# Layers 1 and 2 in pairs of chunks, with picked rows prepared in sets of two

## The chip, the cores and the metric

The kernel runs on one core of one Trainium2 chip. The metric is the device time of one execution in microseconds. Engines are called by their short names: PE (TensorE), DVE (VectorE), ACT (ScalarE), POOL (GpSimd), SP (SyncE).

## The reference

Four layers of a graph network on 12,500 nodes of 48 features and 200,000 edges, sorted by their destination. Each layer normalizes the node rows, forms a message per edge from the row of its source (and, in layers 0 and 3, of its destination and its own features, through a small network), and reduces the messages over each destination: a sum in layers 0, 1 and 3, a maximum in layer 2. Layer 1 weights the source rows by a softmax over the edges of a destination.

```python
    def _L1_gnn_ref(soft_label, e, src, dst):
...
        a = ex / seg_sum[dst]
        msg = soft_label[src] * a[:, None]
        rst = jax.ops.segment_sum(msg, dst, num_segments=N)
        return jax.nn.elu(rst)
...
    def _L2_gnn_ref(h, theta_w, theta_b, phi_w, phi_b, src, dst):
...
        phi_all = h @ phi_w.T + phi_b
        diff = h[dst] - h[src]
        e = diff @ theta_w.T + theta_b + phi_all[src]
        out = jax.ops.segment_max(e, dst, num_segments=N_NODES)
...
    h = jnp.maximum(_layernorm(x, axis=-1), 0.0)
    x = x + _L1_gnn_ref(h, edge_weight1, src, dst)
    h = jnp.maximum(_layernorm(x, axis=-1), 0.0)
    x = x + _L2_gnn_ref(h, L2_gnn_theta_w, L2_gnn_theta_b, L2_gnn_phi_w, L2_gnn_phi_b, src, dst)
```

## The kernel before

Nodes are padded to 12,544, 98 blocks on each of 128 partitions; edges to 200,704, cut into 392 chunks of 512. Everything is unrolled, and each engine's instructions stand in one fixed order; semaphores join them. A ring of 8 slots holds the chunks in flight.

In layers 1 and 2 (the "streamed" ones) a chunk is four blocks of 128 source rows in G4. POOL fetches a block by one indirect DMA (L582), four for an even chunk and three for an odd one. The fourth block of each odd chunk, a "pick", is not fetched: the node rows lie in SBUF too, and PE picks them. There are 196 picks a layer. For each, DVE's mark_nodes (L1068) compares a row of node numbers with the group numbers and so makes 7 one-hot matrices; PE's sum_picks (L786 to L804) multiplies each with 14 blocks of node rows, in two matmuls of 343 columns (layer 1: 7 blocks of 49) or 336 (layer 2), and adds the 7 groups up in two banks; each matmul stands in the trace as two passes, each a weight load and a matmul. DVE then multiplies the 14 blocks by a 0/1 row (pick, L1083, called the choose below) and reduces them to one (L1090), into the slot. One-hot matrices have a ring of four, sums a ring of two.

The rest of the chunk's work on DVE: turn_in (L1103) transposes the four blocks into PSUM, scan_streams (L1122) runs two scans of 128 columns, turn_out (L1131) transposes the result back to O, and SP stores it. In layer 1, ACT multiplies the rows by their weights first (L720). DVE takes these stages with fixed lags: marks at 0, choose and reduce at 4, turn-in at 5, scan at 6, turn-out at 7. DVE's own results are waited for by semaphores, too.

Who waits for whom around the change: PE waits for a pick's one-hot matrices (onehot_made) and for the choose two picks before (pick_chosen); DVE's choose waits for PE (pick_summed); POOL may gather chunk n when chunk n - 8 has been turned in (turned_in); SP loads masks (L427) after scans and the rows of node numbers (L438) after marks. Between layers there is a node phase of gathers (L596), normalization on DVE and the store of the new table. Layers 0 and 3 take another path through PE.

The wait that frees POOL's slots:

```python
                    if n >= RING:
                        pool.wait_ge((transposed if l in MLP else turned_in)[l], n - (RING - 1))
```

## Time and profile before

| | |
|---|---|
| median of 3 runs | 10002.39 us (10001.24 to 10016.04) |
| the profiled execution | 10004.11 us, of which the span 10002.8 us |
| mean granted TensorE clock | 0.784 |
| streaming of layer 0 | 0 to 2611 us (with the setup) |
| streaming of layer 1 | 2761 to 4921 us |
| streaming of layer 2 | 5091 to 7244 us |
| layer 3 | 7528 to 9820 us |
| busy, whole span | PE 71%, PE weight loads 48%, DVE 48%, POOL 62%, ACT 20% |

Between the stretches lie the node phases. "Busy" counts an engine's instructions, without the issue of a DMA. A row of the timeline tells in brackets for how long the engine had stood idle before the instruction, and what released it; "remote" is a semaphore whose sender the trace doesn't show, and "issue" an idle time without any wait that the trace shows.

### The profile page before, as it was taken

The numbers are of one execution on the slowest core, as the hardware profiler recorded it, in microseconds if no ns is written. First come the engines' busy times: TensorE is split into PE (matmuls) and PEld (weight loads), VectorE is DVE, ScalarE is ACT, GpSimd is POOL, SyncE is SP. The second block draws the span as 40 slices with busy tenths as digits, with TensorE's granted clock in tenths as the row PEclk, the third lists the DMA queues.
The fourth block names the chain that finished last, engine by engine and source line by source line (L and its number), as shares of the span: only waits on it lengthen the run. The fifth ranks groups of instructions, "written<-read, shape, count | busy, mean of one in ns | idle before, by whom it ended". The sixth has DMA issues, their size and how long they took to land. (4 is left out here: it accounts for less than half of the span.)

```text
span 10002.8 us, 78917 instructions
## 1 busy us (share of the span) xinstructions
PE 7077.9 (71%) x22904; PEld 4769.0 (48%) x22904; DVE 4810.7 (48%) x7063; ACT 1962.4 (20%) x4698; POOL 6234.5 (62%) x6577
## 2 busy tenths in 40 slices
PE   0466666767378888888668888888706888888883
PEld 0355555555245455554345555555404555555552
DVE  5244444444445555555655555555543444444443
ACT  4122222222111111111210000000002333333331
POOL 6666666666556666666555666656576666666665
PEclk9866666666588888888778888888856887888886
DMA  7344333333222222222212222222213333333332
GB/s 255 71 85 85 83 86 86 85 85 85 56 54 58 57 61 57 61 57 61 48 43 51 54 51 54 54 51 51 53 30 69 78 80 78 79 78 78 80 79 48
DMA packets 1036651, 703.90 MB, mean 70 GB/s; under 512 B 598899, under 2 KB 943845, under 8 KB 1036101
## 3 DMA queue, kind: packets, MB, share of 16 engines
q1 hardware_dynamic: 808400, 481.97, 17.6%
q0 software_dynamic: 211728, 174.66, 12.3%
q10 hardware_dynamic: 16100, 42.23, 1.1%
q8 instruction: 194, 3.18, 0.1%
q14 instruction: 229, 1.87, 0.1%
HBM read 460.42 MB, written 237.79 MB: 70 GB/s over the span
## 5 line engine op out<-in xcount | busy, mean ns | idle before, releaser
L582 POOL DMA_INDIRECT G<-table,idx x3136 | 2958.7, 943 | 1623.4 <-issue 863.3
L582 POOL DMA_INDIRECT G<-table,e_dst x2744 | 2588.8, 943 | 1711.1 <-DVE pT L1103 850.5
L1033 DVE TENSOR_TENSOR_SCAN K<-mask_f,K,pT 48x512 f32<-48x512 bf16 x784 | 1008.1, 1286 | 2668.9 <-remote 1568.4
L854 PEld LDWEIGHTS pRows<-w,S 128*128 128x128 f32 x6272 | 1602.8, 328 | 567.9 <-issue 524.6
L854 PE MATMUL pRows<-w,S 128*128 128x48 f32 x6272 | 1459.0, 388 | 0.4 <-DVE S L1045 0.4
L800 PE MATMUL pRows<-h,K 128*128 128x343 f32 x2744 | 901.9, 479 | 336.5 <-issue 320.4
L823 PE MATMUL pT<-ident,G 128*112 128x128 f32 x3136 | 662.0, 351 | 643.9 <-DMA G<-first_rows 349.1
L800 PE MATMUL pRows<-e_all,K 128*128 128x336 f32 x2744 | 906.4, 480 | 218.8 <-issue 203.5
L800 PE MATMUL pOdd<-h,K 128*128 128x343 f32 x2744 | 897.3, 477 | 190.2 <-issue 162.6
L823 PEld LDWEIGHTS pT<-ident,G 128*112 128x112 f32 x3136 | 554.5, 196 | 957.3 <-issue 666.1
L800 PE MATMUL pOdd<-e_all,K 128*128 128x336 f32 x2744 | 890.2, 474 | 162.3 <-issue 153.2
L800 PEld LDWEIGHTS pRows<-h,K 128*128 128x128 f32 x2744 | 545.9, 200 | 678.7 <-issue 439.5
L835 PE MATMUL pEven<-K,w 128*128 128x512 f32 (+1 forms) x784 | 602.6, 862 | 348.3 <-DVE S L1045 333.5
L835 PE MATMUL pOdd<-K,w 128*128 128x512 f32 (+1 forms) x784 | 608.6, 870 | 339.3 <-DVE S L1045 316.2
L800 PEld LDWEIGHTS pRows<-e_all,K 128*128 128x128 f32 x2744 | 556.7, 204 | 555.2 <-issue 337.9
L800 PEld LDWEIGHTS pOdd<-h,K 128*128 128x128 f32 x2744 | 545.0, 200 | 530.1 <-issue 289.8
L800 PEld LDWEIGHTS pOdd<-e_all,K 128*128 128x128 f32 x2744 | 546.5, 201 | 490.3 <-issue 271.5
L720 ACT ACTIVATE G<-G,ex 128x49 f32<-128x49 f32 x1568 | 376.8, 324 | 1783.0 <-DVE G L1090 1386.2
L1083 DVE TENSOR_TENSOR H<-pOdd,e_halves 128x686 f32<-128x686 f32 (+1 forms) x196 | 168.3, 859 | 1058.0 <-remote 859.3
L1122 DVE TENSOR_TENSOR_SCAN S<-mask_f,S,pT 128x128 f32<-128x128 f32 (+1 forms) x1568 | 635.2, 445 | 0.0
L1083 DVE TENSOR_TENSOR H<-pRows,e_halves 128x686 f32<-128x686 f32 (+1 forms) x196 | 168.3, 859 | 914.5 <-remote 769.6
L693 ACT ACTIVATE K<-pT 48x512 f32<-48x512 f32 x784 | 459.6, 586 | 582.8 <-PE pT L823 249.2
(166 smaller groups left out, 6216.7 us busy)
## 6 DMA issues: line engine op xcount, KB each, us to landing
mask_f<-same_row SPq DMA_DIRECT2D x392, 256.0 KB
prefix<-O SPq DMA_DIRECT2D x392, 256.0 KB
G<-first_rows SPq DMA_DIRECT2D x784, 96.0 KB
prefix<-O SPq DMA_DIRECT2D x392, 192.0 KB
G<-table,idx POOLq DMA_INDIRECT x3136
G<-table,e_dst POOLq DMA_INDIRECT x2744
first_rows<-zeros ACTq DMA_DIRECT2D x14, 2688.0 KB
K<-in_ea_dram SPq DMA_DIRECT2D x588, 64.0 KB
```

Source lines behind the costliest of these rows:

```text
L582: pool.indirect_dma_start(rows[:, slot, j, 0:widths[l]], None, table[l], bass.IndirectOffsetOnAxis(ap=at[:, n, j:j + 1], axis=0))\
L693: act.activation(K[0:D, c.slot, :], pT[c.slot % 2][0:D, :], ACT.Copy).then_inc(src_copied[l], 1)
L720: last = act.activation(g, g, ACT.Copy, scale=ex[:, c.n, j:j + 1])
L800: last = pe.matmul(pick_sum[i % 2][:, k, 0:HALF_SPAN * widths[l]], onehot[:, i % PICK_RING, g, :], node_rows[:, first:first + HALF_SPAN, : ...
L823: last = pe.transpose(o[0:rows_T, :, j], G[:, c.slot, j, 0:rows_T], ident[:, :])
L835: pe.matmul(pH1[c.slot % 2][:, :], w[0:k, :], K[0:k, c.slot, :], start=True, stop=True)\
L854: last = pe.matmul(o, s[:, :, j], (w2_0 if l == 0 else w3_3)[:, :], start=True, stop=True)
L1033: dve.tensor_tensor_scan(K[r, c.slot, :], mask_of(c, r), pT[c.slot % 2][r, :], K[r, (c.slot - 1) % RING, CHUNK - 1:CHUNK], ALU.mult, ALU.add)\
L1083: dve.tensor_tensor(made.rearrange("p (k b d) -> p k b d", k=2, d=w), pick_sum[s][:, :, 0:HALF_SPAN * w].rearrange("p k (b d) -> p k b d", ...
L1122: dve.tensor_tensor_scan(S[:, c.slot % 4, half], mask, pT[c.slot % 2][:, half], S[:, (c.slot - 1) % 4, half.stop - 1:half.stop], op0, op1)\
```

## The change

Layers 1 and 2 go by duos (two chunks), and picks by sets of two; a set belongs to two duos. A one-hot group has ten blocks instead of fourteen divided into two halves, so a pick takes ten matmuls, nine of 490 columns and one of 392 (480 and 384 in layer 2). The one-hot matrices have four buffers (three in K, one in spare room of G), the sums four banks. Per set there is one wait and one signal on either side (sets_marked, sets_summed). In a set's step DVE does both chooses and then both marks of the set after next; the reduces (place) follow in the next step. Turn-in, scan and turn-out take two chunks each, the scans 256 columns; most waits of DVE on its own results go, and `scanned` counts duos. POOL's slots are freed by the scan of the duo and no more by the turn-in of the chunk. ACT weights by duos. SP loads a half's masks in one transfer and stores four chunks at once. The marks of layer 1's first two sets are made at the end of layer 0, and PE sums these two sets within the node phase, group by group as h_made comes; in layer 2 the first two sets are marked at its start. At the start of both layers DVE places both first sets before it turns anything in. Orders of layers 0 and 3 are as before.

DVE in the middle of layer 1, before: one pick and the chunk that follows it (mark, choose, reduce, turn-in, two scans, which stand there as SCALAR_TENSOR_TENSOR, turn-out).

```order
L1068 TENSOR_TENSOR K<-mask_f,pEven 128x896 [waits pick_summed1,pick_row_in0]
L1083 TENSOR_TENSOR H<-pOdd,e_halves 128x686 [waits picked1,pick_summed1]
L1090 TENSOR_REDUCE G<-H 128x49 [waits turned_in1,pick_chosen1]
L1103 STREAM_TRANSPOSE pT<-G 128x256 [waits scanned1,weighted1]
L1122 SCALAR_TENSOR_TENSOR S<-mask_f,S,pT 128x128 [waits turned_out1,scanned1,turned_in1]
L1122 SCALAR_TENSOR_TENSOR S<-mask_f,S,pT 128x128
L1131 STREAM_TRANSPOSE O<-S 128x2x4x32 [waits rows_stored2,scanned1]
```

The same after: from the wait for one set's sum to the scans that follow.

```order
L1124 TENSOR_TENSOR H<-pRows,e_halves 128x490 [waits sets_summed1]
L1124 TENSOR_TENSOR H<-pRows,e_halves 128x490
L1112 TENSOR_TENSOR K<-mask_f,pEven 128x1280 [waits pick_row_in0]
L1112 TENSOR_TENSOR K<-mask_f,pEven 128x1280
L1188 STREAM_TRANSPOSE O<-S 128x2x4x32 [waits half_stored0,scanned1]
L1188 STREAM_TRANSPOSE O<-S 128x2x4x32
L1138 TENSOR_REDUCE G<-H 128x49 [waits sets_marked1]
L1138 TENSOR_REDUCE G<-H 128x49
L1163 STREAM_TRANSPOSE pT<-G 128x2x128 [waits weighted1]
L1163 STREAM_TRANSPOSE pT<-G 128x2x128
L1178 SCALAR_TENSOR_TENSOR S<-mask_f,S,pT 128x256 x2
```

Two chooses and two marks now stand together behind one wait, and turn-out, reduces, turn-in and scan behind these.

PE in layer 1, before: three picks; h are the node rows, K the one-hot matrices, pRows and pOdd the sums.

```order
L800 MATMUL pOdd<-h,K 128x343 [waits pick_chosen1,onehot_made1]
L800 MATMUL pOdd<-h,K 128x343 x13
L800 MATMUL pRows<-h,K 128x343 [waits pick_chosen1,onehot_made1]
L800 MATMUL pRows<-h,K 128x343 x13
L800 MATMUL pOdd<-h,K 128x343 [waits pick_chosen1,onehot_made1]
L800 MATMUL pOdd<-h,K 128x343 x13
```

After: one set and the beginning of the next (G is the spare one-hot buffer).

```order
L827 MATMUL pRows<-h,K 128x490 [waits sets_marked1]
L827 MATMUL pRows<-h,K 128x490 x17
L827 MATMUL pRows<-h,K 128x392 x2
L827 MATMUL pOdd<-h,K 128x490 [waits sets_marked1]
L827 MATMUL pOdd<-h,G 128x490
L827 MATMUL pOdd<-h,K 128x490
```

Each wait is now followed by twenty matmuls of two picks, where fourteen of one followed.

POOL at the start of layer 1, before: the gathers of eight chunks, and of the two after them.

```order
L582 DMA G<-table,e_dst 128x49 [waits G4_zeroed,idx4_in,h_stored1]
L582 DMA G<-table,e_dst 128x49 x27
L582 DMA G<-table,e_dst 128x49 [waits turned_in1]
L582 DMA G<-table,e_dst 128x49 x3
L582 DMA G<-table,e_dst 128x49 [waits turned_in1]
L582 DMA G<-table,e_dst 128x49 x2
```

After:

```order
L610 DMA G<-table,e_dst 128x49 [waits G4_zeroed,idx4_in,h_stored1]
L610 DMA G<-table,e_dst 128x49 x27
L610 DMA G<-table,e_dst 128x49 [waits scanned1]
L610 DMA G<-table,e_dst 128x49 x6
L610 DMA G<-table,e_dst 128x49 [waits scanned1]
L610 DMA G<-table,e_dst 128x49 x6
```

A wait comes for each pair of chunks, on the scan's signal.

The diff, cut to its core:

```diff
-PICK_GROUPS = 7
+PICK_SPAN = 10
 PICK_SLOTS = (1, 3, 5, 7)
 PICK_COLUMN = TJ - 1
-PICK_AHEAD = 5
-PICK_RING = 4
+PICKS_IN_SET = 2
...
+def in_steps(stages, count):
+    for step in range(count + max(lag for lag, _ in stages)):
+        for lag, stage in stages:
+            if lag <= step < count + lag:
+                stage(step - lag)
...
+    SPAN = PICK_SPAN
+    PICK_GROUPS = -(-B // SPAN)
+    SETS = NP // PICKS_IN_SET
...
+        K_all = K[:, :, :].rearrange("p a n -> p (a n)")
+        onehot = [K_all[:, i * PICK_GROUPS * P:(i + 1) * PICK_GROUPS * P].rearrange("p (g n) -> p g n", n=P)
+                  for i in range(3)]
+        onehot.append(G[:, :, :, :].rearrange("p a b c -> p (a b c)")[:, RING * TJ * WIDE:RING * TJ * WIDE + PICK_GROUPS * P]
+                      .rearrange("p (g n) -> p g n", n=P))
...
+        pick_sum = pO + [pH1[1], pH2[1]]
...
+                def load_masks(half, l=l):
+                    if half >= HALVES:
                         return
...
+                    if half >= 2:
+                        sp.wait_ge(scanned[l], CH // 2 * (half - 1))
                     cols = CH * QUAD * TJ
...
+                    mrow, rows = (decay_row, mask_f) if l == 1 else (restart_row, mask_h)
+                    by_stream = mrow.rearrange("(a e) -> a e", a=QUADS)[:, half * cols:(half + 1) * cols]
+                    sp.dma_start(rows[:, 2 * (half % 2), 0:cols],
+                                 by_stream.rearrange("a (o e) -> a o e", o=1).to_broadcast([QUADS, QUAD, cols]))\
+                      .then_inc(stream_mask_in[half % 2], 16)
...
+                    sp.wait_ge(turned_out[l], half + 1)
+                    first = half % 2 * CH
+                    sp.dma_start(rows_view[half * CH:(half + 1) * CH, :, :].rearrange("c p w -> p c w"),
+                                 O[:, first:first + CH, 0:TJ * WIDE]).then_inc(half_stored[half % 2], 16)
...
+                    sp.wait_ge(pick_stored, 16)
+                    sp.wait_ge(scanned[0], NCH)
+                    for half in range(2):
+                        load_pick_rows(half, 1)
...
-                    if n >= RING:
-                        pool.wait_ge((transposed if l in MLP else turned_in)[l], n - (RING - 1))
+                    if l in MLP and n >= RING:
+                        pool.wait_ge(transposed[l], n - (RING - 1))
+                    if l in STREAMED and n >= RING and n % 2 == 0:
+                        pool.wait_ge(scanned[l], (n - RING) // 2 + 1)
...
+                    for n in (2 * d, 2 * d + 1):
+                        act.wait_ge(gathered[n % RING], gathered_by(l, Chunk(0, n)))
+                    if d == 0:
                         act.wait_ge(ex_turned, 1)
...
+                    if d < 4:
+                        act.wait_ge(first_sets_picked[l], d // 2 + 1)
+                    else:
+                        act.wait_ge(scanned[l], d // 2 * 2 - 2)
...
+            def add_picks(l, picks, g):
+                first, stop = g * SPAN, min((g + 1) * SPAN, B)
+                for i in picks:
+                    last = pe.matmul(pick_sum[i % 4][:, 0:(stop - first) * widths[l]], onehot[i % 4][:, g, :],
+                                     (h if l == 1 else hq)[:, first:stop, :].rearrange("p b d -> p (b d)"),
+                                     start=g == 0, stop=g == PICK_GROUPS - 1)
+                return last
             def sum_picks(l):
+                first_sets = 2 if l == 1 else 0
                 if l == 1:
-                    pe.wait_ge(h_made[1], NQ)
+                    pe.wait_ge(sets_marked[l], 2)
+                    for g in range(PICK_GROUPS):
+                        pe.wait_ge(h_made[1], -(-min((g + 1) * SPAN, B) // NODE_BLOCKS))
+                        last = add_picks(l, range(2 * PICKS_IN_SET), g)
+                    last.then_inc(sets_summed[l], 2)
                 else:
                     pe.wait_ge(hq_copied, 4 * NQ)
...
+                for k in range(first_sets, SETS):
+                    pe.wait_ge(sets_marked[l], k + 1)
                     for g in range(PICK_GROUPS):
...
+                        last = add_picks(l, range(k * PICKS_IN_SET, (k + 1) * PICKS_IN_SET), g)
+                    last.then_inc(sets_summed[l], 1)
...
+                def choose_and_mark(k, l=l):
+                    w = widths[l]
+                    dve.wait_ge(sets_summed[l], k + 1)
+                    for i in range(PICKS_IN_SET):
+                        pick = k * PICKS_IN_SET + i
+                        last = dve.tensor_tensor(chosen_rows[i][:, 0:SPAN * w].rearrange("p (b d) -> p b d", d=w),
+                                                 pick_sum[pick % 4][:, 0:SPAN * w].rearrange("p (b d) -> p b d", d=w),
+                                                 chosen_part[:, pick, :].rearrange("p (b o) -> p b o", o=1)
+                                                 .to_broadcast([P, SPAN, w]), ALU.mult)
+                    if k + 2 < SETS:
+                        last = mark_set(k + 2)
+                    last.then_inc(sets_marked[l], 1)
+                def place(k, l=l):
+                    w = widths[l]
+                    dve.wait_ge(sets_marked[l], k + 3)
+                    for i in range(PICKS_IN_SET):
+                        slot = PICK_SLOTS[(k * PICKS_IN_SET + i) % len(PICK_SLOTS)]
+                        last = dve.tensor_reduce(G4[:, slot, PICK_COLUMN, 0:w],
+                                                 chosen_rows[i][:, 0:SPAN * w].rearrange("p (b d) -> p d b", d=w),
+                                                 AX, ALU.add)
+                    return last
+                def place_next(d):
+                    if d % 2 == 0 and d >= 2 and d // 2 + 1 < SETS:
+                        place(d // 2 + 1)
+                def choose_next(d):
+                    if d % 2 == 1 and d // 2 + 2 < SETS:
+                        choose_and_mark(d // 2 + 2)
+                def turn_in(d, l=l):
+                    if l == 2 and d < 4:
+                        dve.wait_ge(first_sets_picked[l], d // 2 + 1)
                     if l == 1:
-                        dve.wait_ge(weighted[l], c.n + 1)
+                        dve.wait_ge(weighted[l], d + 1)
                     else:
...
+                        for n in (2 * d, 2 * d + 1):
+                            dve.wait_ge(gathered[n % RING], gathered_by(l, Chunk(0, n)))
+                    for i in range(2):
+                        last = dve.transpose(by_half(pT[d % 2][:, :], i),
+                                             by_row(G4[:, (2 * d + i) % RING, :, :].rearrange("p j w -> p (j w)")))
...
+                def scan_streams(d, l=l):
+                    half = d // 2
+                    if d % 2 == 0:
+                        dve.wait_ge(stream_mask_in[half % 2], ((l - 1) * TURNS + half // 2 + 1) * 16)
+                    cols = 2 * QUAD * TJ
+                    mask = (mask_f if l == 1 else mask_h)[:, 2 * (half % 2), d % 2 * cols:(d % 2 + 1) * cols]
                     op0, op1 = (ALU.add, ALU.max) if l == 2 else (ALU.mult, ALU.add)
                     for fb in range(2):
...
+                        at = slice(fb * cols, (fb + 1) * cols)
+                        last = dve.tensor_tensor_scan(S_duo[:, d % 2, at], mask, pT[d % 2][:, at],
+                                                      S_duo[:, (d - 1) % 2, at.stop - 1:at.stop], op0, op1)
+                    last.then_inc(scanned[l], 1)
+                def turn_out(d, l=l):
+                    dve.wait_ge(scanned[l], d + 1)
+                    if d % 2 == 0 and d >= 4:
+                        dve.wait_ge(half_stored[d // 2 % 2], ((l - 1) * TURNS + d // 4) * 16)
+                    for i in range(2):
+                        last = dve.transpose(by_row(O[:, (2 * d + i) % RING, 0:W4]), by_half(S_duo[:, d % 2, 0:CHUNK], i))
+                    if d % 2 == 1:
+                        last.then_inc(turned_out[l], 1)
+                def first_sets(l=l):
+                    for k in range(2):
+                        choose_and_mark(k)
+                        place(k).then_inc(first_sets_picked[l], 1)
+                        dve.wait_ge(first_sets_picked[l], k + 1)
...
+                    for k in range(2):
+                        mark_set(k).then_inc(sets_marked[l], 1)
                 if l in STREAMED:
...
+                    first_sets()
...
                 stages = {0: [(0, spread_dst), (2, scan)],
-                          1: [(0, mark_nodes), (PICK_AHEAD - 1, pick), (PICK_AHEAD, turn_in),
-                              (PICK_AHEAD + 1, scan_streams), (PICK_AHEAD + 2, turn_out)],
-                          2: [(0, mark_nodes), (PICK_AHEAD - 1, pick), (PICK_AHEAD, turn_in),
-                              (PICK_AHEAD + 1, scan_streams), (PICK_AHEAD + 2, turn_out)],
+                          1: [(2, turn_out), (0, place_next), (0, turn_in), (1, scan_streams), (0, choose_next)],
+                          2: [(2, turn_out), (0, place_next), (0, turn_in), (1, scan_streams), (0, choose_next)],
                           3: [(0, spread_dst), (2, scan)]}[l]
-                pipeline(dve, stages, TURNS, 1)
+                if l in MLP:
+                    pipeline(dve, stages, TURNS, 1)
+                else:
+                    in_steps(stages, DUOS)
...
+                    dve.wait_ge(pick_stored, 16)
+                    link(dve.tensor_copy(span_id, pick_id[:, SPAN:SPAN + PICK_GROUPS]))
+                    for k in range(2):
+                        mark_set(k, 1).then_inc(sets_marked[1], 1)
                     dve.memset(G4.rearrange("p a j w -> p (a j w)"), 0.0).then_inc(G4_zeroed, 1)
```

## Rows read from the trace of the kernel before

**Rows 1.** The stretches: us, busy us (instructions) of each engine, granted clock, DMA share, GB/s

```profile
2761.00:4921.00 2160.00, 1773.33 (x5488) 1090.82 (x5488) 1165.25 (x2156) 378.10 (x1569) 1294.30 (x1372) 0.89 0.27 58
...
5091.00:7244.00 2153.00, 1767.82 (x5488) 1103.17 (x5488) 1156.62 (x2156) 0.00 (x0) 1294.44 (x1372) 0.88 0.24 52
```

**Rows 2.** Layer 1, groups by line: names, shapes, count | busy us, mean ns | idle before

```profile
L582 POOL DMA_INDIRECT G<-table,e_dst x1372 | 1294.3, 943 | 852.1 <-DVE pT L1103 438.9 <-issue 403.7 <-DMA table<-h 9.5
...
L1122 DVE TENSOR_TENSOR_SCAN S<-mask_f,S,pT 128x128 f32<-128x128 f32 x784 | 317.5, 444 | 0.0
L1090 DVE TENSOR_REDUCE G<-H 128x49 f32<-128x686 f32 x196 | 259.5, 1324 | 6.7
L1068 DVE TENSOR_TENSOR K<-mask_f,pEven 128x896 f32<-128x896 f32 x196 | 205.4, 1049 | 3.7 <-DMA mask_f<-pick_row 3.7
L1103 DVE STREAM_TRANSPOSE pT<-G 128x256 f32<-128x256 f32 x392 | 169.9, 433 | 0.9 <-issue 0.8
L1131 DVE STREAM_TRANSPOSE O<-S 128x256 f32<-128x256 f32 x392 | 164.1, 419 | 0.0
L1083 DVE TENSOR_TENSOR H<-pRows,e_halves 128x686 f32<-128x686 f32 x98 | 84.9, 866 | 489.1 <-remote 402.8 <-PE pOdd L800 72.2 <-issue 13.4
```

**Rows 3.** Timeline in layer 1: start us, us, engine, line, operation [idle before <-releaser]

```profile
4835.26 8.33 PE L800 MATMUL pRows<-h,K 128*128 128x343 f32 x28 [0.51 <-DVE H L1083]
...
4837.11 0.94 POOL L582 DMA_INDIRECT G<-table,e_dst  x1 [5.67 <-DVE pT L1103]
...
4843.43 8.25 PE L800 MATMUL pOdd<-h,K 128*128 128x343 f32 x28
...
4846.13 0.85 DVE L1083 TENSOR_TENSOR H<-pRows,e_halves 128x686 f32<-128x686 f32 x1
...
4851.52 2.76 PE L800 MATMUL pRows<-h,K 128*128 128x343 f32 x9
...
4858.44 0.73 PE L800 MATMUL pRows<-h,K 128*128 128x343 f32 x1 [2.35 <-issue]
...
4862.08 0.94 POOL L582 DMA_INDIRECT G<-table,e_dst  x1 [0.30 <-issue]
...
4866.98 0.87 DVE L1083 TENSOR_TENSOR H<-pOdd,e_halves 128x686 f32<-128x686 f32 x1 [14.87 <-remote]
...
4869.84 0.94 POOL L582 DMA_INDIRECT G<-table,e_dst  x1 [6.81 <-DVE pT L1103]
...
4871.31 8.25 PE L800 MATMUL pOdd<-h,K 128*128 128x343 f32 x28
...
4886.06 0.95 POOL L582 DMA_INDIRECT G<-table,e_dst  x1 [0.30 <-issue]
4886.90 0.87 DVE L1083 TENSOR_TENSOR H<-pOdd,e_halves 128x686 f32<-128x686 f32 x1 [7.99 <-remote]
...
4889.78 0.94 POOL L582 DMA_INDIRECT G<-table,e_dst  x1 [2.77 <-issue]
```

**Rows 4.** The waits of layer 1: us in total, times, longest us

```profile
DVE H L1083 <- remote: 770.4, 64, 28.2
...
POOL G L582 <- DVE pT L1103: 438.9, 75, 8.8
```

**Rows 5.** Timeline where the layers begin, DVE and POOL

```profile
2623.52 1.81 DVE L1153 STREAM_TRANSPOSE ex<-e_w 128x1568 f32<-128x1568 f32 x1 [10.34 <-DMA e_w<-ex_row]
...
2761.31 0.94 POOL L582 DMA_INDIRECT G<-table,e_dst  x1 [9.54 <-DMA table<-h]
...
2813.47 0.94 POOL L582 DMA_INDIRECT G<-table,e_dst  x1 [8.78 <-DVE pT L1103]
...
5090.92 0.94 POOL L582 DMA_INDIRECT G<-table,e_dst  x1 [25.65 <-DMA table<-e_all]
...
5143.13 0.94 POOL L582 DMA_INDIRECT G<-table,e_dst  x1 [8.83 <-DVE pT L1103]
```

**Rows 6.** The page's part 3, DMA queues: packets, MB, share of 16 engines

```profile
q8 instruction: 194, 3.18, 0.1%
```

More of the change, by code:

```diff
@@ L115, in build @@
     NCH = E // CHUNK
+    DUOS = NCH // 2
+    HALVES = NCH // CH
     NQ = B // NODE_BLOCKS
@@ L341, in build @@
         rows_stored = per_pair("rows_stored")
+        half_stored = [sem(f"half_stored{i}") for i in range(2)]
         KROWS = {0: 128, 3: 112}
@@ L412, in _ @@
                 rows_view = prefix[l].rearrange("(n p j) d -> n p (j d)", p=P, j=TJ)
-                def load_masks(c, l=l):
-                    if c.slot % CH:
+                def load_masks(half, l=l):
+                    if half >= HALVES:
                         return
-                    half = c.slot // CH
-                    if not (c.fixed and c.n < RING):
-                        sp.wait_ge(scanned[l], 2 * (c.n - CH))
-                    mrow = decay_row if l == 1 else restart_row
+                    if half >= 2:
+                        sp.wait_ge(scanned[l], CH // 2 * (half - 1))
@@ L422, in load_masks @@
                     cols = CH * QUAD * TJ
-                    for a in range(QUADS):
-                        qs = slice(a * QUAD, (a + 1) * QUAD)
-                        mdst = mask_f[qs, 2 * half, 0:cols] if l == 1 else mask_h[qs, 2 * half, 0:cols]
-                        edges = bass.ds(c.n * (QUAD * TJ) + a * STREAM, cols)
-                        sp.dma_start(mdst, mrow[edges].rearrange("(o n) -> o n", o=1).to_broadcast([QUAD, cols]))\
-                          .then_inc(stream_mask_in[half], 16)
@@ L501, in _ @@
                 if l == 0:
+                    sp.wait_ge(pick_stored, 16)
+                    sp.wait_ge(scanned[0], NCH)
+                    for half in range(2):
+                        load_pick_rows(half, 1)
                     sp.wait_ge(ex_stored, 32)
@@ L520, in _ @@
             sp.wait_ge(out_stored, 16 * NQ)
-            for pair in range(PAIRS):
-                sp.wait_ge(rows_stored[pair], 16 * TURNS * 4)
+            for stored in rows_stored + half_stored:
+                sp.wait_ge(stored, 16 * TURNS * 2)
             for l in (0, 1, 3):
@@ L586, in _ @@
                     pool.wait_ge(places_made, 2)
-                for pair in range(PAIRS):
-                    pool.wait_ge(rows_stored[pair], 16 * TURNS * (l + 1))
+                layers_stored = 1 if l < 2 else 2
+                if l in MLP:
+                    for stored in rows_stored:
+                        pool.wait_ge(stored, 16 * TURNS * layers_stored)
+                else:
+                    for stored in half_stored:
+                        pool.wait_ge(stored, 16 * TURNS * layers_stored)
                 v = l + 1
@@ L725, in copy_rows @@
                     if c.at_pair_start and not (c.fixed and c.n < RING):
-                        act.wait_ge(rows_stored[c.pair], (l * TURNS + c.turn) * 16)
+                        act.wait_ge(rows_stored[c.pair], ((0 if l == 0 else TURNS) + c.turn) * 16)
                     W = TJ * widths[l]
```

212 lines of the change are left out of this document (77 added, 135 removed).

## Prediction

> **What bounds the kernel now.** I read the stretches first, then the groups of instructions by line, then the timeline of layer 1, last the waits. The change touches layers 1 and 2, which take 2160 and 2153 us, and in neither is any engine full: POOL is busy for 1294 us, PE for 1773, DVE for 1165 of layer 1 [rows 1]. POOL's own floor is higher than its busy time: a gather takes 0.943 us [rows 2], but in a run of them 21 start from 4837.11 to 4862.08, 1.25 us apart [rows 3], and 1372 x 1.25 = 1715 us. So some 445 us a layer go to no engine's own work; 1.574 us pass for each gather (2160 / 1372) instead of 1.25.
>
> The timeline shows where. POOL gathers in bursts. One runs from 4837.11 to 4863.02 (21 gathers), then POOL stands for 6.81 us; the next has 14 gathers, until 4887.00, then 2.77 us [rows 3]. During a burst PE's results reach DVE late. PE ends a pick at about 4843.5 and DVE multiplies it at 4846.13, with no idle time ahead of that; PE ends the next at about 4851.5, and DVE, which has nothing else to do, starts only at 4866.98, after 14.87 us put down to "remote", 3.96 us after POOL's last gather ended. The same in the second burst: a pick that ends at about 4879.5 is taken up at 4886.90, 0.1 us before the last gather's end [rows 3]. PE suffers too: after nine more pairs of the third pick single matmuls follow 2 us and more apart [rows 3]. The layer's sums agree: DVE's product waits 770 us for "remote", and POOL 439 us for DVE's turn-in, which frees its slots [rows 4].
>
> What separates a sum that is heard from one that isn't is the amount that PE issued since the burst began. A pick is 28 pairs of weight load and matmul in 8.25 us. When the first sum of the burst ends PE has issued some 22 pairs in the burst, and it is heard; at 50 pairs it isn't, and in the second burst it isn't at 33 [rows 3]. The crawl begins near 59. So a sum that ends up to about 22 pairs into a burst comes in time, one from 33 on waits for the burst's end, and in between the rows do not say. I take this as the mechanism, inferred from these places; the trace gives no name to the queue.
>
> **What the change does to the engines' own work.** POOL: nothing; 14 gathers for a set of two picks, 17.5 us. PE: ten matmuls of 490 columns in place of fourteen of 343, so the same 4802 columns a pick: 16.5 us a set, and 40 pairs in place of 56. DVE's chooses shrink from 0.866 to 0.62 us (490/686), the reduces from 1.324 to 0.95, the marks grow from 1.05 to 1.50 (1280/896); the transposes keep 0.43 and 0.42 us each [rows 2], and two scans of 256 cost at most what four of 128 do now, 4 x 0.445 = 1.8, and taken as 1.5. That is 1.24 + 3.0 + 1.9 + 1.7 + 3.0 + 1.7 = 12.5 us a set. All three are below or near POOL's 17.5 us, as they were before: the layer's time is set by how long bursts and gaps are, so this is what I work out.
>
> **The gap.** Today one sum, once heard, frees slots after a choose, a reduce and a turn-in: 2.88 us from 4886.90 to 4889.78 [rows 3]. Afterwards a slot is freed by the scan of a duo, and between the wait for a set and that scan stand both chooses (1.24), both marks of the set after next (3.0), the turn-out of an older duo (0.84), both reduces (1.9), a turn-in (0.85) and the scan (1.5): 9.3 us, and 0.3 until POOL starts. Everything queued behind DVE's wait for sets_summed waits with it, POOL behind that. When the sum is heard has two ends: 0.1 us before the last gather's end and 3.96 us after it [rows 3]. The gap is then 9.5 to 13.6 us, against 2.8 and 6.8 today. I take the middle, 11.5.
>
> **The burst.** Each set lets DVE release 14 gathers. At a burst's end PE has usually finished one set and is in the next one, already marked, so DVE gets that set and soon the other: 28 gathers. The set after is marked 4.2 us after the first choose and the burst starts 5.4 us later. If PE goes straight on with it, 13 of its 40 pairs lie ahead of the burst and it ends at pair 27, in the undecided band; if PE still sums the set between, it ends beyond pair 40 and is late. So bursts are of 28, or, when both sets were finished in the gap, of 42:
> 28 gathers: 28 x 1.25 + 11.5 = 46.5 us, 1.661 a gather, 2279 us a layer;
> 42 gathers: 52.5 + 11.5 = 64.0 us, 1.524 a gather, 2091 us a layer.
> I take two of 28 for one of 42, since with PE's crawl in the long burst two finished sets are the rarer case: 157.0 us for 98 gathers, 1.602, so 2198 us: +38 us in layer 1 and +45 in layer 2. For the bounds: only 28 and the longest gap give 48.6 / 28 = 1.736 and 2381 us, +221 and +228; only 42 and the middle gap give -69 and -62.
>
> **The ends of the layers.** Layer 1 begins with 35 gathers, from 2761.31 until 8.78 us before 2813.47 [rows 5]. The two sets that PE now sums during the node phase let DVE start earlier, but the third set's 40 pairs all end within POOL's first burst, which again holds 35 gathers (eight chunks and one duo freed by the first scan); heard 3.96 us after 2804.69, and 9.6 later POOL resumes at 2818.2: +5 us, where an on-time signal would give a gain of some 35. Layer 2 has no sums ahead: DVE wants two whole sets (80 pairs) before it turns in anything, so the first burst is 28 gathers, until 5090.92 + 35 = 5125.9; PE then needs some 16 pairs more (7 to 13 us), and choose, mark, reduce, turn-in and scan follow. That is near the 5143.13 of now with seven gathers fewer [rows 5], 11 us, and up to 8 us later: +15.
> The four marks at the end of layer 0 (4 x 1.50 = 6.0 us) and the load of their rows stand where DVE waited 10.34 us for the edge weights [rows 5]: taken as nothing, at most 6 us without that cover. SP's masks in one transfer instead of four, its wider stores and the few small setup operations of under 0.5 us have queues that stand idle; nothing, either way by 1 us. Layers 0 and 3 keep their orders.
>
> **Sum.** The profiled run took 10004.1 us (span 10002.8), 1.7 above the median. 10004.1 + 38 + 45 + 5 + 15 = 10,107, so 10,105 in terms of the median.
>
> **A rule beside it.** The instruction queue carried 194 packets and 3.18 MB, 16.4 KB each [rows 6]; PE's crawl is not lined up with anything in that view. The Trainium skill, Runtime: NRT & Kernel Launch, section Instruction fetch mechanics, says that each engine's next block of 256 instructions (16 KiB) is fetched while the current one runs and that this is hidden. The block size agrees with the trace; a hidden fetch would mean that the number of PE's instructions in a burst is no cause, and the second rival below would follow.
>
> **Rivals.** (1) Faster, the bursts grow: 27 pairs into a burst is still heard, or PE gets enough done in the longer gap. With 42 throughout the sum is 10004 - 69 - 62 + 20 = 9,893; with 56 (70.0 + 11.5 = 81.5, 1.455 a gather, 1997 us a layer) 9,705. For it: PE issues 20 pairs a pick instead of 28 and one signal per set. Against: a set holds 40 pairs, and 33 were already too many. (2) Much faster: the lateness does not come with PE's instructions at all but with the fine hand-over of one pick at a time, which goes; then POOL's floor holds, 2 x 1715 in place of 4313, and some 9,140. Against: DVE stands at one signal while PE has ended its work 15 us before [rows 3], and that signal stays. (3) No change: longer bursts pay just for the longer gaps. One of 28 for two of 42 gives 174.5 / 112 = 1.558, 2138 us: 10004 - 22 - 15 + 20 = 9,987. (4) My forecast, slower: the release behind marks, reduces and scan lengthens every gap by some 5 to 7 us while a set of 40 pairs isn't heard in a burst. It decides as soon as more than about half of the bursts hold 28.
>
> **How the numbers follow.** Slower (forecast and its bounds, 10,025 to 10,300 for most of it): 0.50. Rival 3: 0.13. Rival 1: 0.31. Rival 2: 0.06. The likeliest single time is 10,105. The range leaves out rival 2 and the worst bound: 9,700 (bursts of 56) to 10,300 (about all of 28 with the middle gap, 10004 + 119 + 126 + 20 = 10,269, and a little for the gap). About 0.2%, 20 us, is what a measurement of this kernel can tell from no change: faster 0.37, same 0.13, slower 0.50.
>
> **What would show it.** In the timeline of layer 1: runs of 28 and 42 gathers, and POOL's idle time before a run's first at 9.5 to 13.6 us, put down to the scan. In the waits: DVE's product after "remote" for over 10 us at a time, about 50 to 70 times a layer. PE's pairs near 0.41 us apart early in a run (8.25 / 20), and crawling late in it. The step on the burst is wrong if DVE takes up a set within 2 us of PE's end while POOL gathers; the step on the gap if the marks or the scan don't stand between. The whole is wrong if POOL runs without gaps of over 3 us: then it is rival 2.

## The result: slower by 2.8%, and the profile after

The changed kernel takes 10287.11 us (median of 8 runs, 10269.77 to 10305.53), the kernel before 10003.67 (8 runs): a ratio of 1.0278, interval 1.0265 to 1.0291. I had forecast 10,105. The direction held and the time lies inside the range; the loss is 2.8 times what I forecast. The profiled execution took 10276.97 us, its span 10275.8.

Where the 273.0 us of span went is read from the first gathers of the layers (POOL's timeline, where the streaming begins and after its first run of gathers):

```profile
2761.45 0.94 POOL L610 DMA_INDIRECT G<-table,e_dst  x1 [9.21 <-DMA table<-h]
...
2819.53 0.95 POOL L610 DMA_INDIRECT G<-table,e_dst  x1 [14.62 <-DVE S L1178]
...
5234.65 0.95 POOL L610 DMA_INDIRECT G<-table,e_dst  x1 [25.66 <-DMA table<-e_all]
...
5290.33 0.95 POOL L610 DMA_INDIRECT G<-table,e_dst  x1 [20.96 <-DVE S L1178]
```

Layer 1 starts when it did [rows 5]. From there to layer 2's first gather 2473.2 us pass, 2329.6 before: +143.6. From layer 2's first gather to layer 3's it is 2561.8 (5234.65 to 7796.48) against 2428.7 (5090.92 to 7519.57): +133.2. The rest gives 4 back. The streaming itself, from a layer's first gather to its last, grew by more, by 156.5 and 151.8 us; from there to the next layer's first gather 12.9 and 18.6 us less pass than before.

The groups of layer 1 by line, which answer to [rows 2]:

```profile
L610 POOL DMA_INDIRECT G<-table,e_dst x1372 | 1297.6, 946 | 1005.0 <-DVE S L1178 592.1 <-issue 403.7 <-DMA table<-h 9.2
...
L1178 DVE TENSOR_TENSOR_SCAN S<-mask_f,S,pT 128x256 f32<-128x256 f32 x392 | 263.3, 711 | 0.0
L1112 DVE TENSOR_TENSOR K<-mask_f,pEven 128x1280 f32<-128x1280 f32 x144 | 208.9, 1479 | 3.2 <-issue 3.2
...
L1138 DVE TENSOR_REDUCE G<-H 128x49 f32<-128x490 f32 x196 | 179.7, 957 | 0.1
...
L1124 DVE TENSOR_TENSOR H<-pRows,e_halves 128x490 f32<-128x490 f32 x98 | 60.6, 660 | 550.1 <-remote 515.3 <-PE pRows L827 16.1 <-issue 14.1
```

POOL's and DVE's own times are as worked out (chooses 0.66 us for 0.62, marks 1.48 for 1.50, reduces 0.957 for 0.95, scans 0.71 for 0.75). POOL's idle time behind DVE rose from 439 to 592 us, and it now ends with the scan. The waits of layer 1, then of layer 2 (us in total, times, longest), against [rows 4]:

```profile
DVE H L1124 <- remote: 1109.6, 53, 28.4
...
POOL G L610 <- DVE S L1178: 592.1, 48, 16.3
```

```profile
DVE H L1124 <- remote: 1100.4, 51, 32.2
...
POOL G L610 <- DVE S L1178: 576.2, 41, 21.0
```

One run of gathers and the gap behind it, layer 1, in the timeline; it answers to [rows 3]:

```profile
4072.48 0.95 POOL L610 DMA_INDIRECT G<-table,e_dst  x1 [13.62 <-DVE S L1178]
...
4091.20 8.81 PE L827 MATMUL pRows<-h,K 128*128 128x490 f32 x21
...
4102.25 0.57 PE L827 MATMUL pRows<-h,K 128*128 128x490 f32 x1 [2.23 <-issue]
...
4106.24 0.95 POOL L610 DMA_INDIRECT G<-table,e_dst  x1 [0.31 <-issue]
...
4112.11 1.24 DVE L1124 TENSOR_TENSOR H<-pOdd,e_halves 128x490 f32<-128x490 f32 x2 [25.63 <-remote]
4113.27 1.48 DVE L1112 TENSOR_TENSOR K<-mask_f,pEven 128x1280 f32<-128x1280 f32 x1
...
4116.75 1.84 DVE L1138 TENSOR_REDUCE G<-H 128x49 f32<-128x490 f32 x2
4118.50 0.78 DVE L1163 STREAM_TRANSPOSE pT<-G 128x256 f32<-128x256 f32 x2
4119.18 1.34 DVE L1178 TENSOR_TENSOR_SCAN S<-mask_f,S,pT 128x256 f32<-128x256 f32 x2
...
4120.80 0.95 POOL L610 DMA_INDIRECT G<-table,e_dst  x1 [13.61 <-DVE S L1178]
```

28 gathers, until 4107.19. The set in pOdd was ended by PE at 4091.2; DVE takes it up at 4112.11, 4.92 us after POOL has stopped, and POOL goes on 8.69 us later. Counted in the timeline, layer 1 has 35 runs of 28, 6 of 42, 5 of 14 and two of 35; layer 2 has 23 of 28, 17 of 42 and two of 7. Taking all runs of a length together, the median time from POOL's last gather to DVE's choose is 3.9 us after 21 gathers (kernel before), 5.0 and 4.9 after 28 (layers 1 and 2), 5.9 after 35, 7.6 and 7.5 after 42. The five runs of 14 follow a pause of under 3.3 us, and after them the median is 5.4 us, so the run's own length doesn't set it alone. A run of 42 ends like this:

```profile
3133.37 0.94 POOL L610 DMA_INDIRECT G<-table,e_dst  x1 [0.30 <-issue]
...
3141.92 1.24 DVE L1124 TENSOR_TENSOR H<-pRows,e_halves 128x490 f32<-128x490 f32 x2 [28.40 <-remote]
...
3150.62 0.94 POOL L610 DMA_INDIRECT G<-table,e_dst  x1 [16.31 <-DVE S L1178]
```

The trace also records the signals themselves, the semaphores' updates (not all of them), and these tell who is late. In layers 1 and 2 of the changed kernel DVE starts its choose 0.02 us (median) after a late signal of PE was recorded, so DVE isn't held back; its marks take 1.48 us in the runs as in the gaps. The signals of DVE and ACT are recorded 0.01 us after the instruction's end (medians), and none of 696 is 5 us late. Only PE's are, and by degrees, as one sorts the sums that end within a run by how many pairs PE had issued since its start. In the kernel before 77 of 81 with up to 24 pairs are signalled within 1 us; 58 with 25 to 39 pairs are late by 5.6 us in the median, and 45 of these arrive while POOL still gathers; all 83 with 40 pairs and more arrive after the run. In the changed kernel the 26 with 30 to 39 pairs are 2.6 to 21.9 us late, 23 of them still within the run, and 71 of 73 with 40 and more arrive after it.

### The profile page after: what moved, and what is told of

Its sections match the earlier page's. It is cut to its first block, busy times and chain, and to the rows that moved or that the text cites. A ratio compares the mean times of both kernels' runs of the same rounds, so it can differ in the third digit from the quotient of the medians.

```text
span 10275.8 us, 67788 instructions
## 1 busy us (share of the span) xinstructions
PE 7123.3 (69%) x19768; PEld 4172.2 (41%) x19768; DVE 4661.4 (45%) x6284; ACT 1965.1 (19%) x4698; POOL 6251.9 (61%) x6577
## 4 chain that ended last, share of the span: by engine, by line
PE 44%; issue 13%; another core or an unknown queue 8%; POOL 3%; DVE 3%; ACT 2%; DMA 0%; ACTq 0%; DVEq 0%; POOLq 0%; SPq 0%
PE pRows L827 16%; PE pOdd L827 16%; PE pRows L897 3%; PE pEven L885 3%; POOL R L629 2%; PE pOdd L885 2%; PE pT L866 2%; PE pOdd L878 1%; PE pEven L878 1%; ACT H L736 1%; POOL first_rows L571 1%; POOL G L610 0%; DVE S L1178 0%; ACT K L726 0%
## 5 line engine op out<-in xcount | busy, mean ns | idle before, releaser
L827 PE MATMUL pRows<-h,K 128*128 128x490 f32 (+1 forms) x1960 | 930.5, 622 | 352.3 <-issue 267.9
L827 PE MATMUL pRows<-e_all,K 128*128 128x480 f32 (+1 forms) x1960 | 870.1, 594 | 228.6 <-issue 221.2
L827 PEld LDWEIGHTS pRows<-h,K 128*128 128x128 f32 x1960 | 402.4, 206 | 869.2 <-issue 784.5
L827 PEld LDWEIGHTS pRows<-e_all,K 128*128 128x128 f32 x1960 | 393.4, 201 | 698.1 <-issue 677.3
L1124 DVE TENSOR_TENSOR H<-pRows,e_halves 128x490 f32<-128x490 f32 (+1 forms) x196 | 120.3, 655 | 1187.7 <-remote 1129.9
L827 PE MATMUL pOdd<-e_all,G 128*128 128x480 f32 x980 | 518.2, 604 | 139.1 <-issue 138.9
L827 PE MATMUL pOdd<-e_all,K 128*128 128x480 f32 x980 | 517.7, 604 | 130.6 <-issue 130.6
L827 PE MATMUL pOdd<-h,K 128*128 128x490 f32 x980 | 525.8, 613 | 118.2 <-issue 118.2
L827 PE MATMUL pOdd<-h,G 128*128 128x490 f32 x980 | 519.5, 606 | 120.2 <-issue 120.1
L765 ACT ACTIVATE O<-pRows 128x192 f32<-128x192 f32 x784 | 256.4, 327 | 1604.0 <-remote 1190.7
```

The costliest lines, as they stand in the source:

```text
L765: act.activation(O[:, c.slot, 0:W], pO[c.slot % 2][:, 0:W], ACT.Copy).then_inc(rows_copied[l], 1)
L827: last = pe.matmul(pick_sum[i % 4][:, 0:(stop - first) * widths[l]], onehot[i % 4][:, g, :], (h if l == 1 else hq)[:, first:stop, :].rearr ...
L1124: last = dve.tensor_tensor(chosen_rows[i][:, 0:SPAN * w].rearrange("p (b d) -> p b d", d=w), pick_sum[pick % 4][:, 0:SPAN * w].rearrange(" ...
```

## The experiments

"Theory" is: sums that PE ends late in a run, counted in PE's pairs, reach DVE only when POOL pauses; a gap is that lateness plus DVE's chain ahead of the release. The runs were made on several chips, on which the kernel before took 9,928 to 10,009 us, so ratios to the kernel before on the same chip are compared. By the signals above, "only when POOL pauses" is too strong between 25 and 39 pairs.

**The chain ahead of the release.** Marks moved behind the scan:

```diff
-                    if k + 2 < SETS:
-                        last = mark_set(k + 2)
-                    last.then_inc(sets_marked[l], 1)
+                    last.then_inc(sets_chosen[l], 1)
+                def mark_after(k, l=l):
+                    if k + 2 < SETS:
+                        mark_set(k + 2).then_inc(sets_marked[l], 1)
...
-(1, scan_streams), (0, choose_next)]
+(1, scan_streams), (0, mark_next), (0, choose_next)]
```

> The changed kernel, but DVE marks the set after next behind the reduces, turn-in and scan, no longer between the chooses and these. My theory: the gap shrinks by the two marks, 2.9 us, from 13.7 to 10.8 after 28 gathers; the next set is marked 4.6 us later, so the runs of 42 go to 28. 34.8 + 10.8 = 45.6 us per 28, 1.63 a gather, 2234 us a layer: about 10,170. Rival: the marks are what PE waits for, so marking later costs as much as it gives: 10,290 or slower.

Measured 10135.76 us, ratio 1.0125 (1.0108 to 1.0142). 47 of layer 1's 48 runs with a gap behind them and 44 of layer 2's 48 hold 28 gathers, with gaps of 10.92 and 10.59 us on average: both as expected. The time is 34 us under the expected 10,170.

```profile
DVE H L1125 <- remote: 2254.3, 98, 32.2
...
POOL G L611 <- DVE S L1187: 1034.2, 98, 21.3
```

98 waits of 10.6 us in both layers, about one behind each run; the lateness itself is unmoved (medians 5.05 and 4.95 us after 28).

Slots freed by the turn-in:

```diff
-                        pool.wait_ge(scanned[l], (n - RING) // 2 + 1)
+                        pool.wait_ge(turned_in[l], max((n - RING) // 2, 1))
```

> The changed kernel, but POOL's slots are freed by the turn-in of a duo, as in the kernel before, and not by its scan. My theory: each gap starts a new run 1.4 us earlier (the scan), 49 + 44 gaps: about 10,155. Rival: POOL runs only as far ahead as DVE lets it anyway, the next release is late by as much: 10,287.

Ratio 1.0182 (1.0165 to 1.0199): 0.96 points less than the changed kernel's, some 96 us. The sign and most of the size are the theory's (1.4 us in each of some 93 gaps is 1.3 points). After runs of 42 gaps are 14.81 and 14.68 us instead of 16.28 and 15.89.

Both together:

> The changed kernel with the marks behind the scan and the release by the turn-in, without a pause: DVE's chain ahead of the release is two chooses, a turn-out, two reduces and a turn-in, 4.4 us in place of 8.7. If a gap is the time until the sum is heard plus this chain: 4.9 + 4.4 + 0.3 = 9.6 us after runs of 28 (no runs of 42), 34.7 + 9.6 = 44.3 us per 28, 2171 us a layer; ratio to before 1.0278 less 0.023, about 1.005. Rival: what one takes out of the chain the sum's lateness takes back, since PE then has less time in the gap: runs of 14 among those of 28, ratio 1.013 or more.

Ratio 1.0037 (1.0023 to 1.0051). 47 and 48 runs of 28, mean gaps 9.56 and 9.65 us (medians 9.56 and 9.42): in the median a lateness of 4.93 and 4.85 plus 4.64 and 4.57 from the choose to POOL. So a gap is the sum of the two terms, and the lateness doesn't take back what the chain gives. Taking 4.1 us out of the chain gives back 2.4 of the 2.8 points; the kernel is then still slower than the one before, by about a third of a point.

**Pairs or time.** PE sums half the groups:

```diff
-                    for g in range(PICK_GROUPS):
+                    for g in range(PICK_GROUPS // 2):
```

> The changed kernel, but from the third set of a layer on PE adds up only five of the ten groups, so the picked rows are partly missing from the result: 20 pairs of weight load and matmul a set, and 8.25 us. If the number of PE's pairs in a run decides (heard up to some 25 to 30): runs of 56 gathers and more, about 1.50 us a gather or less, 2,060 us a layer or less, under 9,830. If the time since the run's start decides (heard up to some 12 us): the set marked some 12 us after the run's start is late whatever it holds, runs of 42 with gaps of 16, 1.62 a gather, 10,200. If only PE's and DVE's own chain decides: PE 8 us less per wait, some 98 waits in both layers, 9,500.

Ratio 0.9908 (0.9888 to 0.9927), 9916 us; 23 of the 25 runs with a gap behind them in each layer hold 56 gathers, which only the count of pairs had expected; a chain of PE and DVE alone would have given 9,500. Gaps are 17.50 and 15.20 us, longer than I assumed, so the time stayed above 9,830. The lateness is 8.8 us in layer 1, but 6.7 in layer 2, less than the 7.5 after 42 gathers in the changed kernel: the length of the run alone doesn't give it.

16 matmuls of one column more:

```diff
+                    if pad and 0 < g < PICK_GROUPS - 1:
+                        pe.matmul(pick_sum[i % 4][:, 0:1], onehot[i % 4][:, g, :], zeros[:, 0:1],
+                                  start=False, stop=False)
```

> The changed kernel; from the third set of a layer on PE gets 16 more matmuls a set, each of one column of zeros: 72 pairs a set in place of 40, at perhaps 3 us more. If PE's number of pairs in a run of gathers decides: no set that is marked in the gap can be heard in the run that follows, the runs of 42 go, PE crawls earlier, and the two sets of a run of 28 are no more finished in time: 10,500 or more. If the time since the run's start decides, or PE's own time: the 3 us lie beside POOL's 17.5 us a set, and the time stays within 10,290 to 10,400.

Ratio 1.0807 (1.0785 to 1.0828), 10736 us. The small matmuls cost 3.6 us a set directly (0.22 us a padded group in the timeline), so 20 us a set, 1960 us a layer; a layer takes 2539. The time is as the count of pairs had it. No run of 42 is left: 49 of 14 and 23 of 28 in layer 1. The waits of both layers:

```profile
POOL G L610 <- DVE S L1181: 1674.9, 149, 36.0
...
DVE H L1127 <- PE pOdd L827: 1080.0, 61, 30.1
DVE H L1127 <- PE pRows L827: 1072.0, 58, 34.4
DVE H L1127 <- remote: 498.3, 38, 25.9
```

DVE now waits for a PE that itself crawls. Where the crawl begins tells count and time apart: in the kernel before (runs of 21) at a median of 62 matmuls and 17.6 us into the run, in the changed kernel (28) at 66 and 26.4 us, with the added matmuls (28) at 72 and 19.4 us. The counts (layer 1, the one-column matmuls counted) lie within 16%, the times 50% apart. With half the groups the crawl begins at 71 and 72 matmuls, but 48 and 43 us into the run.

For the signals the count reads otherwise. Of 66 sums that end with 40 to 51 pairs in a run here, 24 are signalled within 1 us and 57 within the run, though some half of the pairs have one column; in the changed kernel none of 73 with 40 and more came at once. So for a signal a one-column pair counts for much less than a wide one, and the theory fails there where it counts all pairs alike. The time since the run's start is not what counts either: of the sums that end between 8 and 14 us into a run the kernel before (24 to 41 pairs) signals 3 of 61 within 1 us, and the kernel before with groups of ten (below, 19 to 21 pairs) 25 of 25. Whether it is the wide pairs or their columns that count these runs don't tell.

**Pauses of POOL.** POOL waits for its own last gather after every 14:

```diff
                             .then_inc(gathered[slot], 16)
+                    if l in STREAMED and n % CH == CH - 1:
+                        pool.wait_ge(gathered[slot], gathered_by(l, Chunk(0, n)))
```

> The changed kernel, but in layers 1 and 2 POOL waits after every 14 gathers until the last of them has landed, before it issues the next. My theory: a sum that PE ends late in a run of POOL's gathers reaches DVE only after that run has ended, and the longer the run, the later (4.9 us after 28 gathers, 7.6 after 42, with 21 in the kernel before 4.0, with 14 about nothing). Short pauses then let every sum through: 14 gathers x 1.25 + some 2.5 us of landing = 20 us a set, 98 x 20 = 1960 us a layer against some 2290, so about 9,620 us. Rival: the gaps are the chain of PE and DVE itself (16.5 us of sums, 8.7 of DVE behind them), and POOL's run has no part in it; then a pause of POOL gains nothing, and the time stays at 10,290 or goes up, by up to 2.5 x 196 = 490 us.

Ratio 0.9998 (0.9987 to 1.001): a wait added to POOL takes back the whole loss, 2.8 points. The rival had no gain, so POOL's runs do have a part; but 9,620 was far off. Waits in layer 1, then in layer 2:

```profile
DVE H L1126 <- remote: 27.2, 1, 27.2
...
POOL G L610 <- DVE S L1180: 12.7, 2, 12.4
```

```profile
DVE H L1126 <- remote: 746.7, 38, 30.0
POOL G L610 <- DVE S L1180: 304.3, 52, 13.9
```

In layer 1 one late sum is left of 53, but a pause is 4.76 us, not 2.5. In layer 2 most pauses are 1.5 to 2 us, and sums are late again.

The same pause in the kernel before:

> The kernel before, with the same wait of POOL after every 14 gathers in layers 1 and 2. My theory: no gap of 6.8 us after runs of 21, some 20 us per 14 gathers, 1960 us a layer against 2155: about 9,610 us. Rival: the gaps come from the chain of PE and DVE, which is untouched: 10,004 or more.

Ratio 0.9931 (0.9915 to 0.9948), a gain, but a sixth of what I expected: DVE still waits 1295 us for remote there, 123 times, and its gaps are 3.4 and 3.1 us on average.

Pause, late marks and release by the turn-in in one:

> The changed kernel with three things: POOL's pause after 14 gathers, marks behind the scan, release by the turn-in. My theory: with the pause of 4.7 us that layer 1 showed no sum is late there and the two others gain nothing, 2150 us; in layer 2, where the pause was 1.7 us and sums were late 38 times, each such gap shrinks by 4.3 us: 10,014 less 160, about 9,850. Rival: the later marks make PE start later and cost as much: 10,014.

Ratio 0.9826 (0.9777 to 0.9875; three executions of 9724 to 9732 us, one of 9822), about the 1.6 points expected, but from the other layer: layer 1 took 1980 us from first to last gather (pauses of 3.07 us; products wait for remote for 1.9 us in all), layer 2 2084 (53 late sums, 869 us). With a memset behind the pause in layer 2:

```diff
+                        if l == 2:
+                            pool.memset(e_w[:, :], 0.0).then_inc(idled, 1)
+                            pool.wait_ge(idled, n // CH + 1)
```

> As the combined kernel, but in layer 2 POOL's pause after 14 gathers is longer by a memset on POOL of 128 x 1568 elements, some 1.4 us and a little for its wait: some 3.2 to 3.5 us instead of 1.7. My theory: a pause of some 3 us (what layer 1 had) is enough for every sum to be heard, so the gaps of 4.1 us on average become 3.4, no product waits for remote for over 10 us, and layer 2 takes some 98 x 20.6 = 2020 us instead of 2084: ratio to before about 0.976. Rival: late sums in layer 2 have another cause than the short pause; then the memset only adds, about 98 x 1.5 = 150 us, ratio 0.997.

Ratio 0.9938 (0.9922 to 0.9955). In layer 2 one product still waits for remote, 9.1 us, and no other, as expected, but pauses are 4.62 us, not 3.4, and the layer takes 2134 us. In layer 1, whose code is that of the run before, a third of the pauses are now 1.5 to 2 us, and there are 57 late sums (934 us). So the same pause was of another length in another run, which was also on another chip; what sets it isn't shown, and a pause made of a landing is not under control. The last kernel uses two memsets instead:

```diff
-                        pool.wait_ge(gathered[slot], gathered_by(l, Chunk(0, n)))
+                        for size in (EC, 1000):
+                            idles[0] += 1
+                            pool.memset(e_w[:, 0:size], 0.0).then_inc(idled, 1)
+                            pool.wait_ge(idled, idles[0])
```

> As the changed kernel with the marks behind the scan and the release by the turn-in, and in layers 1 and 2 POOL does two memsets after every 14 gathers (1568 and 1000 elements a partition, each waited for), some 2.9 us between two runs of gathers, without waiting for a landing. My theory: it is the length of POOL's pause that lets sums be heard, and in the runs so far layers whose pauses were mostly 2.5 us and more had no late sum, those with 1.5 to 2 us had 50 to 60: so no late sums in either layer, 17.2 + 2.9 = 20.1 us per 14 gathers, 1970 to 2000 us a layer in place of 2136 and 2127; ratio to before about 0.972. Rival: the landing that the pause waited for is what matters (its transfers must be gone): late sums again, 50 and more in each layer, ratio 0.99 or more.

9687.63 us, ratio 0.9757 (0.9744 to 0.977): the fastest version, 2.4% under the kernel before and 5.1% under the changed one. The layers take 2030 and 1997 us. Beside the run with the same two changes and no pause (1.0037) the pauses are worth 2.8 points. The time is the theory's within 0.4 of a point; the reason given for it is not (both layers):

```profile
DVE H L1135 <- remote: 1569.5, 132, 23.2
...
POOL G L614 <- DVE pT L1182: 133.3, 23, 8.3
```

Sums are still late 132 times, but POOL stands behind DVE for 133 us instead of 1168: of the 131 between a layer's first and last gather 102 are taken up while POOL gathers and 29 in a pause, mostly before POOL's slots are used up. "No late sums" was wrong as the reason; the late sums are the rival's (66 in each layer), the time isn't. Whether a pause of 2.7 us is too short or a landing is needed for sums to be in time stays open: the only layers with next to none late had pauses of 3.1 us and more on average, all of them with a landing.

**One part alone.** The kernel before with groups of ten:

```diff
-                        for k in range(2):
-                            first = g * SPAN + k * HALF_SPAN
-                            last = pe.matmul(pick_sum[i % 2][:, k, 0:HALF_SPAN * widths[l]],
+                        first, stop = g * SPAN, min((g + 1) * SPAN, B)
+                        last = pe.matmul(pick_sum[i % 2][:, 0, 0:(stop - first) * widths[l]],
```

> The kernel before with one part of the change, the groups of ten: a pick is 20 pairs in place of 28, in one bank; chunk by chunk, order and releases as before. My theory: with fewer pairs a pick one more sum is heard in a run, so runs of 21 to 28 with gaps of some 7 us, at most 1.55 us a gather, 2130 us a layer or less: 9,950 or less. Rival: the groups of ten are what costs (marks 0.45 us longer): 10,004 or more.

Ratio 0.9903 (0.9887 to 0.992). All but one or two runs of each layer hold 21 gathers, with gaps of 5.94 and 5.85 us, where the kernel before has 35 of 14 and 39 of 21 in layer 1, 26 and 43 in layer 2: (21 x 1.25 + 5.9) / 21 = 1.53 us a gather. So this part gains 1.0%; sets, duos and their order cost 3.8% on top of it (1.0278 / 0.9903).

With the pause:

> The kernel before with the groups of ten and with POOL's pause after 14 gathers. My theory: with 20 pairs a pick and pauses of 1.7 to 4.7 us most sums are heard: 14 gathers in 17.5 + some 3 us, 98 x 20.5 = 2010 us a layer where groups of ten alone took 2075: ratio to before about 0.977. Rival: chunk by chunk the pause adds to DVE's chain as it did in part in the kernel before with seven groups: ratio 0.99, as without it.

Ratio 0.988 (0.9864 to 0.9897): the rival's value. 134 sums are late (1349 us) with pauses of 3 to 4 us, so with a hand-over for every pick the pause adds about what it gives.

## Why the prediction was right or wrong

- **POOL, PE and DVE have room, and the runs and gaps set the time**: right; a pause in POOL, which adds no work, takes the whole loss away.
- **Runs of 28 and 42**: right. I took two to one; it is 35 to 6 in layer 1 and 23 to 17 in layer 2, together 58 to 23.
- **The chain ahead of the release**: 9.6 us foretold, 8.69 measured in layer 1 (8.62 in layer 2). The runs with late marks and with both changes take parts of it out, and the gap falls by these.
- **When the sum is heard: this term was mis-sized**, and it is the step that failed. In the sum it is the lateness within the gap. I took the middle of two cases, 0.1 us before and 3.96 us after POOL's last gather, that is 1.9, and so gaps of 11.5 us. Measured are 5.0 after 28 and 7.6 after 42, gaps of 13.7 and 16.2. The two cases were runs of 14 and 21 gathers and I applied their middle to runs twice as long. The row that would have told was among my own: after the 35 gathers at the start of layer 1 POOL stood 8.78 us [rows 5], and less the 2.88 of the chain that is 5.9 us of lateness. Nor were the two cases two ends of one wait: the sum taken up 0.1 us before the last gather's end had ended at pair 33, and its signal was some 7.3 us late within the run. So "one from 33 on waits for the burst's end" was wrong too; that holds from about 40 pairs on.
- **What the term is worth**: 3.1 us more after 28 and 5.7 after 42, less 0.9 for the chain, is 2.2 and 4.8 us. In my mix of 28 runs of 28 and 14 of 42 a layer that is 62 + 67 = 129 us a layer, on top of 38 and 45 and of 5 and 15 at the starts. That makes 172 and 189; measured are 144 and 133. It explains the size and overshoots: the gaps come to 592 and 576 us, where my mix with these lengths makes some 610, since in layer 2 longer runs are commoner than I took, and in layer 1 five gaps are under 3.3 us, before runs of 14; and the 13 and 19 us that go behind a layer's last gather were not in my sum.
- **The starts**: layer 1 resumes at 2819.53 (2818.2 foretold), near by luck in part: the signal was 2.0 us later after the last gather than I took, the chain 0.9 shorter. Layer 2's second run starts 55.7 us after the first gather, 52.2 before, with seven gathers fewer, as worked out.
- **Marks at the end of layer 0**: taken as nothing, right for the total, but not for the reason I gave. The rows of node numbers came 8.07 us after DVE was ready, and the edge weights' transpose moved from 2623.52 to 2626.98; layer 1's first gather is 0.14 us later than before:

```profile
2619.24 4.28 DVE L1112 TENSOR_TENSOR K<-mask_f,pEven 128x1280 f32<-128x1280 f32 x3 [8.07 <-DMA mask_f<-pick_row]
...
2626.98 1.75 DVE L1228 STREAM_TRANSPOSE ex<-e_w 128x1568 f32<-128x1568 f32 x1
```

- **Rivals**: that of a fine hand-over (2) is out, since sets hand over coarsely and are as late; that bursts grow with fewer pairs (1) is what the run with half the groups shows, where a set has 20 pairs; 40 are too many. The number of PE's instructions does go with the crawl, but fetching hardly does: of 87 runs with a crawl in the changed kernel five have a packet of q8 during the crawl. In the window 4072 to 4125 us, in which the crawl of 4102 lies, the list of queues (packets, MB, share) has none of it:

```profile
q1 hardware_dynamic: 2016, 2.35, 14.2%
q0 software_dynamic: 920, 0.72, 9.9%
q14 instruction: 1, 0.01, 0.1%
```

## What to carry to other kernels

If a profile shows one engine idle for a "remote" signal while another issues a long run of indirect gathers, count how long that run is and what the sender issued in it, before making hand-overs coarser: here coarser hand-overs made longer runs, and with these the signals came later. Of a term that differs from row to row, look for what it grows with and extend that, instead of taking the middle. And where an engine runs ahead of those it depends on, a short pause of a fixed length in it may be cheaper than the wait that it otherwise runs into.

## What the runs showed of the hardware

While POOL issues indirect gathers in layers 1 and 2, PE's signals are late, in the kernel before from some 25 pairs into the run on, and those of DVE and ACT are not (0.01 us in the median). In the kernel before and the changed one a late signal of PE came the later, the longer POOL's run was: 3.9 us after its end for 21 gathers, 4.9 to 5.0 for 28, 5.9 for 35, 7.5 to 7.6 for 42; with half of PE's groups it was 6.7 to 8.8 after 56. PE itself goes down to a matmul every 1 to 3 us after 62 to 72 matmuls in a run. Added idle time of POOL, of 2.7 us per 14 gathers, took 2.8 points off the time of an otherwise equal kernel (1.0037 to 0.9757). Which queue lies behind all this the trace doesn't name, and it stays open, also whether the recording of the profile has a part in it; so does why a gather's landing took 1.7 us in some stretches and 4.7 in others of the same code.
